# Half the columns of one chunk's two sums added on DVE ahead of the score products

**Profiler page.** One profiled execution on the slowest core, in us unless ns is written; L12 is line 12 of the kernel. 1 busy time (PEld: TensorE's weight loads), 2 busy tenths in 40 slices (PEclk: granted clock), 3 DMA queues, 4 the chain that ended last, 5 costly groups with the idle time before them and its releaser, 6 DMA issues.

```text
span 2208.5 us, 93025 instructions
## 1 busy us (share of the span) xinstructions
PE 2189.7 (99%) x41204; PEld 1295.2 (59%) x41204; DVE 2093.3 (95%) x1923; ACT 1839.7 (83%) x2637; POOL 1190.8 (54%) x664
## 2 busy tenths in 40 slices
PE   9999999999999999999999999999999999999998
PEld 5555556555555655555555555655556555555654
DVE  7799999999999999999999999999999999999984
ACT  7788888888888888888888888888888888888882
POOL 8764656555464564646655465554655555565100
PEclk9999999999999999999999999999999999999999
DMA  5334344344333434344343433434344343433333
GB/s 184 86 75 109 76 99 96 74 100 94 93 82 89 100 80 112 77 97 96 77 99 92 95 81 87 103 81 109 79 93 96 80 100 89 98 82 83 83 70 96
DMA packets 160540, 203.81 MB, mean 92 GB/s; under 512 B 81780, under 2 KB 82436, under 8 KB 159492
## 3 DMA queue, kind: packets, MB, share of 16 engines
q0 software_dynamic: 51712, 103.85, 24.4%
q1 hardware_dynamic: 108420, 93.96, 14.4%
HBM read 83.44 MB, written 45.10 MB: 58 GB/s over the span
## 4 chain that ended last, share of the span: by engine, by line
PE 91%; ACT 3%; issue 3%; POOL 2%; DMA 1%; DVE 0%; SPq 0%; DVEq 0%; POOLq 0%
PE raw L798 76%; PE scores L814 8%; PE raw L767 3%; POOL x_turn L400 2%; PE raw L749 2%; ACT low L463 1%; PE raw L892 1%; ACT skewed L490 1%; ACT high L463 1%; PE raw L888 0%; DMA high<-high 0%; DMA weights_scratch<-folded 0%; ACT high L472 0%; DMA x_mix<-x_scratch 0%; POOL high L418 0%
## 5 line engine op out<-in xcount | busy, mean ns | idle before, releaser
L798 PE MATMUL raw<-products,attn_wt 128*32 128x264 f32 x32768 | 1853.5, 386 | 3.7 <-ACT xt L510 1.6
L798 PEld LDWEIGHTS raw<-products,attn_wt 128*32 128x32 f32 x32768 | 1067.5, 110 | 765.7 <-ACT low L463 16.4
L619 DVE TENSOR_TENSOR products<-xt 128x2112 f32<-128x2112 f32 x512 | 1202.3, 2349 | 1.6 <-ACT xt L510 1.6
L400 POOL DMA_INDIRECT x_turn<-in_tables,ids_sb x512 | 1004.9, 1963 | 367.9 <-PE raw L749 223.7
L463 ACT ACTIVATE high<-raw,g_shift,g_size 128x528 f32<-128x528 f32 x1024 | 810.9, 792 | 106.8 <-PE raw L798 12.8
L463 ACT ACTIVATE low<-raw,small_sb 128x528 f32<-128x528 f32 x1024 | 717.2, 700 | 211.3 <-PE raw L798 194.8
L638 DVE SCALAR_TENSOR_TENSOR high<-low,g_low,high 128x528 f32<-128x528 f32 x1024 | 743.2, 760 | 40.7 <-ACT high L463 39.4
L418 POOL DMA_DIRECT2D high<-high x128 | 163.5, 1286 | 443.0 <-ACT high L472 303.5
L814 PE MATMUL scores<-high,sign_col 128*32 128x264 f32 x3072 | 197.0, 390 | 5.3 <-DMA high<-high 5.3
L472 ACT ACTIVATE high<-high,g_cross 128x528 f32<-128x528 f32 x256 | 185.4, 724 | 0.0
L814 PEld LDWEIGHTS scores<-high,sign_col 128*32 128x32 f32 x3072 | 93.6, 110 | 70.3 <-issue 7.5
(11 more groups left out here) (59 smaller groups left out, 251.1 us busy)
## 6 DMA issues: line engine op xcount, KB each, us to landing
high<-high POOLq DMA_DIRECT2D x128, 528.0 KB
x_scratch<-x_turn SPq DMA_DIRECT2D x128, 256.0 KB, 3.9
x_mix<-x_scratch SPq DMA_DIRECT2D x128, 256.0 KB
x_turn<-in_tables,ids_sb POOLq DMA_INDIRECT x512
weights_scratch<-folded SPq DMA_DIRECT2D x16, 512.0 KB
w_rows<-weights_scratch SPq DMA_DIRECT2D x64, 128.0 KB, 3.7
layer_scratch<-xt SPq DMA_DIRECT2D x1, 3072.0 KB, 14.3
high<-layer_scratch SPq DMA_DIRECT2D x2, 1024.0 KB, 6.0
```

Of the source, the lines that this page charges most:

```text
L400: return pool.indirect_dma_start(out, None, table, bass.IndirectOffsetOnAxis(ap=ids_sb[:, at:at + 1], axis=0))
L619: dve.tensor_tensor(products[parity][:].rearrange("p (q s i) -> p q s i", q=Q, i=F), left, right, ALU.mult).then_inc(products_ready, 1)
L798: last = pe.matmul(raw[UNITS * q:UNITS * (q + 1), at_ring + c, 0:HALF], attn_wt[:, UNITS * w:UNITS * (w + 1)], products[j][:, at:at + HALF ...
```

**Timings so far.**

| what | before |
|---|---|
| time, median of 3 runs (lowest to highest) | 2217.98 us (2211.75 to 2223.01) |
| the profiled execution: its own time / its span | 2210.24 us / 2208.5 us |
| TensorE matmul busy | 2189.7 us (99%) |
| DVE busy | 2093.3 us (95%) |
| ScalarE busy | 1839.7 us (83%) |
| GpSimd busy | 1190.8 us (54%) |
| attention layer on TensorE (L798) | 1853.5 us, 32768 records |
| score on TensorE (L814) | 197.0 us, 3072 records |
| DVE's products (L619) | 1202.3 us, 512 x 2349 ns |
| DVE's adds of waves (L638) | 743.2 us, 1024 x 760 ns |
| granted TensorE clock, mean | 0.999 |

**Reference program.**

```python
row, col = np.triu_indices(33, k=1)
inner = x[:, row] * x[:, col]                                   # 2048 x 528 x 128
fm = jax.nn.relu(jnp.einsum('bpd,ad->bpa', inner, attn_W) + attn_b)
scores = jnp.einsum('ba,bpa->bp', gnn_feature, fm)
attn = jax.nn.softmax(scores, axis=1)
attn_output = jnp.einsum('bp,bpd->bd', attn, inner) * 100.0
z = jnp.concatenate([gnn_feature, attn_output], axis=1)
h = jnp.concatenate([z, gnn_feature], axis=1)
h = jnp.maximum(h @ W_top1 + b_top1, 0.0)
h = jnp.maximum(h @ W_top2 + b_top2, 0.0)
y = h @ W_top3
```

**Change tried.** In chunk 5 of each tile DVE also adds the first 264 columns of the first sum of each step, times the product of the two signs, to those of the second sum. It does so behind the products of three steps later. The score of that chunk then takes only the second sum for these columns, and both sums for the other 264. A table of the products of signs is made once at the start.

```diff
+PAIRS_BEHIND = 3
+SUMMED = 5
...
+        g_summed = sb("g_summed", [P, R * TILES])
...
-            act.wait_ge(g_step, G_STEPS + 1)
+            act.wait_ge(g_step, G_STEPS + 2)
...
+            of_tile = g_sign[:].rearrange("p (t s j) -> p j t s", t=TILES, j=PAIRED)
+            of_one = of_tile[:, :, :, R * SUMMED:R * (SUMMED + 1)]
+            dve.tensor_tensor(g_summed[:].rearrange("p (t s) -> p t s", t=TILES), of_one[:, 0], of_one[:, 1], ALU.mult
+                              ).then_inc(g_step, 1)
...
+            def add_in_part(s, t, j):
+
+                first, second = [high[:, high_slot(1, j), pair, 0:HALF] for pair in range(PAIRED)]
+                dve.wait_ge(g_step, G_STEPS + 2)
+                dve.wait_ge(sum_ready, SLOTS + PAIRED * (s + 1))
+                dve.scalar_tensor_tensor(out=second, in0=first, scalar=g_summed[:, bass.ds(R * t + j, 1)], in1=second,
+                                         op0=ALU.mult, op1=ALU.add).then_inc(crossed, 1)
...
                         multiply(STEPS * t + m, m, parity, j)
+                        behind = m - PAIRS_BEHIND
+                        if behind // R == SUMMED:
+                            add_in_part(STEPS * t + behind, t, behind % R)
...
+                summed = n % CHUNKS == SUMMED
+                if summed:
+                    pe.wait_ge(crossed, R * (n // CHUNKS + 1))
                 for h in range(2):
-                    for pair in range(opening, PAIRED):
+                    for pair in range(1 if summed and h == 0 else opening, PAIRED):
```

More of the change, by code:

```diff
@@ L274, in build @@
         sum_ready = sem("sum_ready")
+        crossed = sem("crossed")
         aligned = sem("aligned")
```

**Effect.** Change in run time: -0.28%.

| what | before | after |
|---|---|---|
| time, median of 20 runs each (lowest to highest) | 2216.55 us (2210.58 to 2223.01) | 2210.97 us (2204.84 to 2213.46) |
| ratio, 95% interval | | 0.9972 (0.9963 to 0.9981) |
| the profiled execution: its own time / its span | 2210.24 us / 2208.5 us | 2211.12 us / 2209.3 us |
| DVE busy | 2093.3 us (95%) | 2114.2 us (96%) |
| score on TensorE, records | 3072 | 2944 |

The two profiled executions don't show it: their spans differ by 0.8 us the other way. Both kernels' times fall into two clusters some 6 us apart: before, 9 runs from 2210.58 to 2212.95 and 11 from 2215.91 to 2223.01; after, 8 from 2204.84 to 2208.38 and 12 from 2210.92 to 2213.46. The medians of the clusters moved from 2211.98 to 2205.58 us and from 2218.14 to 2211.17 us, by 6.4 and 7.0 us.

The account below looks back on a forecast made before the run. The prediction took TensorE, busy 99% of the span, as the bound: 7.2 us leave its queue, and DVE's 26 us of adds fit in its waits. Sum: 2218 - 7 = 2211 us, range 2203 to 2220 us.

Parts of the forecast that it names:

- The gain of TensorE's queue: Score of one odd chunk per tile: eight fewer records of 56 ns, 0.45 us a tile, 7.2 us, all on the path.
- the median fell on 2211 us: Whole kernel: forecast time 2218 - 7 = 2211 us, a gain of 0.33%; chance 0.70 of staying within 0.5%.
- TensorE's shorter queue is the whole cause: TensorE, busy 99% of the span: what shortens its queue shortens the kernel, as long as DVE keeps its lead.
- The size of a half-wide add: On DVE, four a tile: about 0.40 us each, 0.13 us of it fixed; 1.6 us a tile, 26 us in all.
- TensorE doesn't wait for the adds: Last add ends near 1060 us, that chunk's score starts at 1063.69 us, so TensorE shouldn't wait for it.
- DVE's room: DVE's waits of 3.4 us a tile, about 3.0 us with TensorE faster, hold the adds, leaving some 1.3 us.
- the delay is soon made up: On DVE: waits lie just behind the new adds, the first at 1059.41 us, so the adds' delay is soon made up.
- The rival, that DVE becomes the bound: Part of DVE's waits can't be used; 0.75 us a tile missing gives about 2230 us; slower by over 0.5%: chance 0.10.
- DVE has no gap for two thirds of a tile ahead of the adds: On DVE ahead of the adds: no gap for two thirds of a tile, given as a way to DVE becoming the bound.

**Why the prediction was right, and where a step was off.**

- **The gain of TensorE's queue: right.** The prediction took 56 ns for each of the 128 score records that leave the queue, 7.2 us in all. The kernel became 5.6 us faster by the medians of 20 runs each (0.28%, interval 0.19 to 0.37%). The times of either kernel fall into two clusters some 6 us apart, and within them it became 6.4 and 7.0 us faster. In the trace the score of chunk 5 holds up the next products for 1.36 us instead of 1.80 us, 0.44 us a tile or 7.0 us in all.
- **That the median fell on 2211 us: in part luck.** The forecast took 7 us from 2217.98 us, the median of three runs of the kernel before; 20 runs have 2216.55 us. Where a median falls depends on how many runs lie in each cluster, which the prediction did not know of. In a second series of runs the kernel before had 2212.41 us.
- **That TensorE's shorter queue is the whole cause: shown by taking the two halves apart.** In that second series, with those score products left out and no adds made, the kernel took 7.0 us less than before (2205.45 against 2212.41 us), so TensorE's shorter queue is the main cause and makes all of the gain. With the adds made and no product left out, it took the same as before (2212.11 us, ratio 1.0003, interval 0.9992 to 1.0013), so they cost nothing that these runs can tell. The steady stretch of 15 tiles says the same: 1982.0 us before, 1975.5 us without the adds, and 1975.6 us with the whole change when, besides, the DMA add of chunk 2's sums at the start of the run was issued earlier.
- **The size of a half-wide add: right.** It was estimated at 0.40 us, 0.13 us of it fixed; the two durations that the prediction named are of one width and do not give that split. It lasts 492 ns, and the next instruction starts 0.40 us after it; behind a full-width add it was 0.68 us. Half the columns cost 59% of the time, since a part of each instruction doesn't shrink. The Trainium skill ("VectorE: DVE Perf Modes", the section on the TRN2 errata) states that instructions of VectorE which read SBUF run slower than specified "by a fixed cost per instruction, not by a constant factor". The trace agrees as far as a fixed part goes: 0.12 us of the 0.40 us (2 x 0.40 - 0.68).
- **That TensorE doesn't wait for the adds: right.** The last half add ends 3.4 us before the score that reads it (forecast: 3.7 us), and TensorE waited for DVE's products once, for 0.7 us, as before.
- **DVE's room: the mis-sized term.** The prediction counted 3.4 us of DVE's waits a tile, from waits summed over the whole span, and expected 1.3 us to be left. Of the 39.4 us before the adds of waves, 23.9 us lay in the first 300 us. Between 300 and 2100 us, 13.6 tiles, DVE's waits before these adds and before the mixing were 31.2 us, 2.3 us a tile, and 8.9 us, 0.65 us a tile, were left after the change. The result stood because 2.3 us was still more than the 1.6 us of adds and the 0.45 us by which TensorE got faster. The margin was small: with the sums added over all 528 columns, which needs 1.1 us a tile more of DVE, TensorE waited 27.7 us for DVE's products in that stretch and only 3.4 us of the 14.4 us saved on TensorE were left (2209.03 against 2212.41 us).
- **That the delay is soon made up: off.** The waits on which this rested, just behind the place of the adds, are gone in the profile after; DVE runs without one for over 60 us from 1041 us on. The delay is carried along, and it is the lead of DVE's products over TensorE that hides it: counted in the traces for 400 steps, it is never under 1.3 us, before or after. With the sums added over all 528 columns it fell to 0.05 us.
- **The rival, that DVE becomes the bound: it did not come at half the width.** The prediction's reading that DVE has no gap for two thirds of a tile ahead of the adds was too long: in the trace of before it runs without one for 66 us, half a tile, and then waits 0.34 us, some 16 us ahead of the place of the first add.
- **What the prediction left out:** the two single profiles would have told of no change (2208.5 and 2209.3 us). The first tile held a delay of its own: the DMA add of chunk 2's sums, issued from 84.12 us in the one and 88.27 us in the other, left TensorE idle for 0.25 or 4.31 us, and the clock fell behind the longer gap. A second such wait, 0.84 us, lay at 1819 us in the kernel after. Only the stretch of 15 tiles (1982.0 against 1976.2 us) and the repeated runs show the gain.

**What to carry to other kernels.**

Where one engine's queue is full from end to end, work taken off it is worth what its instructions cost in that queue, and work given to another engine is free until its waits in the steady part are used up; count those waits away from start and end, and subtract from them what the faster queue takes away as well. The next helping of the same change can give back most of its gain, as here the second half of the width did. Compare two single profiles by the steady stretch of the same number of tiles before trusting their spans.

**What the runs showed of the hardware.**

A wait of 4.31 us of TensorE at the start cost more than itself: the granted clock read 0.64 in the 4 us in which the wait ended and 0.50, which is 1.2 GHz, in the next 4 us, in which 40 matmul records ran instead of the 76 to 80 of such a stretch at the full clock, before it was back at 1.00. The score and the products behind the wait took 2.8 us more than behind a wait of 0.25 us. The Trainium skill states the principle ("TensorE: Matmul & The Clock Gate", in its Part 1): "the default state is throttled, and activity releases the throttle." The trace agrees: the clock fell behind an idle stretch and rose again in one in which TensorE was busy throughout. The clusters of times, some 6 us apart in both kernels, fit this wait of 4 us and the slower clock behind it, 6.8 us together; the number of runs does not prove it.

The durations of GpSimd's gathers, from 0.94 to 3.4 us at the start, are what moves the issue of the DMA add behind them by some 4 us between executions of nearly the same program. What sets a gather's duration was not tried.
